# First gate of an expert, attention, expert block: operands of the gate products exchanged, first load of x in two pieces

## The chip, the cores and the metric

The kernel runs on one core of one Trainium2 chip. The time is device microseconds (us) of one execution. The engines that matter are TensorE (PE; its loads of the stationary operand are shown apart, as PEld), VectorE (DVE), ScalarE (ACT), GpSimd (POOL) and the DMA queues that SP, ACT and POOL issue to. PSUM is the eight banks into which TensorE writes.

## The reference

`x` has 2048 tokens (8 batches of 256) of 512 float32 numbers. An expert stage, an attention stage and the same expert stage again are each added to it:

```python
x = x + 0.5 * ffn(layernorm(x), gate_w, expert_w)     # gate 512 x 8, experts 8 x 512 x 512
x = x + attention(layernorm(x), ...)                  # 8 heads of 8
x = x + 0.5 * ffn(layernorm(x), gate_w, expert_w)

def ffn(x):
    gate_logits = x @ gate_w                          # 8 logits a token
    top_vals, top_idx = top_k(gate_logits, 2)
    probs = softmax(top_vals)
    return sum over the two chosen experts of probs * (x @ expert_w[e])
```

## The kernel before

All of `x` is kept on the chip in `xres`, as 16 tiles (t = 0 to 15) of 128 tokens. Each engine has a program of its own, in a fixed order written out by hand, and semaphores tie them together. The change lies in the first gate (`gate()` of TensorE, ScalarE and VectorE), which takes about the first 59 us; behind it come the first expert stage, the attention and the second gate and expert stage, each hanging on the one before.

TensorE, first gate. `turned(t)` turns tile t (four transpositions of 128x128, L1084) into PSUM bank t % 4, and ScalarE copies it to `normed_t` (L474). `products(t)` multiplies the turned tile with the gate's weights `gate_sb` (four products, L1106); the weights stand still (8 columns), the turned tile moves through (128 columns), so the logits come out with the 8 experts on the partitions, in bank 4. When four tiles (a quarter) are done, ScalarE copies the bank to `by_expert` (L483), and `logits(i)` turns them with four more small products (L1114) to tokens on the partitions, in bank 7. In front of `products(0)` stands a product that gives the mean of the gate's weights (L1123; the constant `average` stands still with 128 columns, `gate_sb` moves with 8), and VectorE subtracts that mean (L615). The order is `turned(0)`, `turned(1)`, the mean, and then for every t: `turned(t + 2)`, `products(t)`; after tile 7 `prefix(0)`, after tile 11 `inverse(0)` and `prefix(1)`, after tile 15 `inverse(1)` and `prefix(2)`, then `turn_weights` (L1072 to L1078, weights of the attention), `inverse(2)`, products that only fill time (L1090), `prefix(3)`, `inverse(3)`. `prefix` (L1157 to L1161) and `inverse` (L1170) are small float16 products of the routing.

VectorE, first gate. `scaled(q)` takes the mean and variance of quarter q (L602, L605). `choose(q)` takes the best two experts of each token out of the logits (L712 to L726; for q = 0 some memsets go ahead, L709), and releases `prefix(q)`. `place(q)` waits for `prefix(q)` and works out a place in the expert lists for each token (from L740; it ends with the arrays that `inverse(q)` reads, L779, and small sums, L785 to L790). The order is `scaled(0)`, `scaled(1)`, `choose(0)`, `scaled(2)`, `place(0)`, `scaled(3)`, `choose(1)`, `place(1)`, `choose(2)`, `place(2)`, `choose(3)`, `place(3)`, and `end()`, which writes the row numbers `row_int` (L828) by which POOL gathers the experts' rows (L375).

ScalarE, first gate, also normalises each tile (L461, four tiles behind its copies) into four buffers; SP stores them to `xn_rows` (L235), and a buffer is used again when its store has landed. POOL works out the scales of each quarter and then issues the loads of two experts' weights (L356).

Loads. SP loads `x` in four quarters of 1 MB (L225, semaphores `s_x[0]` to `s_x[3]`) and then weights of the attention; ACT loads the gate's weights (L583, `s_gw`).

Of the kernel before, what the change touches and what calls it, by code (L numbers as in the profile page):

```python
# [29 lines left out]
P = 128  # L30
BATCH, SEQ, D = 8, 256, 512
E = 8
# [30 lines left out]
def build(nc, x, wqk, bqk, wv, bv, wo, bo, gate_w, expert_w, out):  # L63
# [5 lines left out]
    with ExitStack() as ctx:  # L69
# [53 lines left out]
        row = [fbuf[:, n, :] for n in range(4)]  # L123
        y_out = [fbuf[:, 4 + n, :] for n in range(U)]
        normed = [fbuf[:, n, :] for n in (0, 1, 4, 5)]
        by_expert = fbuf[0:E, 8, :]
        average = fbuf[:, 5, 0:P]
        normed_t = [fbuf[:, n, :] for n in (2, 3, 6, 7)]
        wqk_nat, wv_nat = rwork[:, 0, :], rwork[0:HD, 2, :]
# [43 lines left out]
        s_lo_again = sem("s_lo_again")  # L173
        s_gsum, s_gc = sem("s_gsum"), sem("s_gc")
        s_natT, s_nat_sb = sem("s_natT"), sem("s_nat_sb")
        s_x = [sem(f"s_x{q}") for q in range(QUARTERS)]
        s_w = [sem(f"s_w{e}") for e in range(E)]
        s_w_hi, s_w_lo = sem("s_w_hi"), sem("s_w_lo")
# [3 lines left out]


        G = sems("gate", "bn", "stat", "eps", "rstd", "shift", "neg", "xn")
        turn = {n: sem("turn_" + n) for n in ("tr", "xt", "mm", "by_e", "logit")}
        G_store = [[sem(f"store{k}{b}") for b in range(GR)] for k in range(2)]
        R = sems("route", "step", "mask", "pref", "wexp", "same", "hot", "used", "took", "sum", "src", "off")
        F = sems("ffn", "tr", "hi", "lo", "mm", "y")
# [32 lines left out]
        @block.sync  # L221
        def _(sp):
            x_q = x_rows.rearrange("(t p) d -> p t d", p=P)
            for q in range(QUARTERS):
                sp.dma_start(xres[:, q * QT:(q + 1) * QT, :], x_q[:, q * QT:(q + 1) * QT, :]).then_inc(s_x[q], 16)  # L225
            sp.dma_start(wqk_nat, wqk).then_inc(s_nat, 16)
            sp.dma_start(wv_nat, wv).then_inc(s_nat, 16)
            sp.dma_start(wo_nat[:, :, 0:HD], wo.rearrange("(c p) j -> p c j", p=P)).then_inc(s_nat, 16)
            sp.dma_start(wo_nat[:, :, HD:HD + 1], bo.rearrange("(c p a) -> p c a", p=P, a=1),
                         allow_slow_non_contiguous=True).then_inc(s_nat, 16)  # L230

            def gate(k):
                for t in range(T):
                    sp.wait_ge(G[k]["xn"], t + 1)
                    sp.dma_start(xn_rows[t * P:(t + 1) * P, :], stored[k][t % GR]).then_inc(G_store[k][t % GR], 16)  # L235

            def scattered(k, tiles):

                for s in range(U):
                    sp.wait_ge(F_st[k][s], 16 * len(range(s, tiles, U)))  # L240

            def load_again(n):

                e = LENT + n
                sp.dma_start(w_raw[:, e * DC * D:(e + 1) * DC * D].rearrange("p (c n) -> p c n", c=DC),
                             expert_w[e].rearrange("(c p) n -> p c n", p=P)).then_inc(s_again[n], 16)

            def load_back(k, t):
                m, _ = home(k, t)
                for j in range(TOPK):  # L250
                    sp.dma_start(back[m][j], y_rows[j * TOK + t * P:j * TOK + (t + 1) * P, :]).then_inc(s_back[m][j], 16)

            def store(t):
                sp.wait_ge(C[1]["both"], t + 1)
                sp.dma_start(out_rows[t * P:(t + 1) * P, :], xres[:, t, :]).then_inc(s_out[t % QT], 16)

            def ffn(k):
                for t in range(BACKED):
                    if t % QT == 0:
                        scattered(k, E * (t // QT) + AHEAD)  # L260
                    if t >= 2:
                        sp.wait_ge(C[k]["both"], t - 1)
                    load_back(k, t)
                    if k == 1 and t >= 2:
                        store(t - 2)
                if k == 1:
                    for t in range(BACKED - 2, BACKED):
                        store(t)

            gate(0)  # L270
            ffn(0)
            scattered(0, NT)
            for t in range(BACKED, T):
                sp.wait_ge(C[0]["both"], t)
                load_back(0, t)
            gate(1)
            sp.wait_ge(R[1]["used"], QUARTERS)
            load_again(0)
            for b in range(GR):
                sp.wait_ge(G_store[1][b], 16 * (T // GR))  # L280
            load_again(1)
            sp.wait_ge(R[1]["wexp"], 1)
            load_again(2)
            ffn(1)
            scattered(1, NT)

            y_pairs = y_rows.rearrange("(j n) d -> n j d", j=TOPK)
            for b in range(QT):
                t = BACKED + b
                sp.dma_start(fbuf[:, 2 * b:2 * b + 2, :], y_pairs[t * P:(t + 1) * P]).then_inc(s_pair[b], 16)  # L290
            for t in range(BACKED, T):
                store(t)
            for b in range(QT):
                sp.wait_ge(s_out[b], 16 * QT)
# [141 lines left out]
        def _(act):  # L436
# [31 lines left out]
            def gate():  # L468

                for t in range(T):  # L470
                    act.wait_ge(turn["tr"], t + 1)
                    if t >= GR:
                        act.wait_ge(turn["mm"], t - GR + 1)
                    nc.scalar.copy(normed_t[t % GR], bank[t % GR][:]).then_inc(turn["xt"], 1)  # L474
                    if t >= GR:
                        normalised(0, t - GR)
                    if t >= T - GR and t % 2 == 0:
                        high_part(0, t % GR // 2)
                    if t % GR == GR - 1:
                        act.wait_ge(turn["mm"], t + 1)  # L480
                        if t >= GR:
                            act.wait_ge(turn["logit"], t // GR)
                        nc.scalar.copy(by_expert[:], bank[4][0:E, :]).then_inc(turn["by_e"], 1)  # L483
                for t in range(T - GR, T):
                    normalised(0, t)
                turned_weights()
                for e in range(1, IN_FFN):
                    for n in range(2):
                        high_part(e, n)
# [104 lines left out]
        def _(dve):  # L594
# [12 lines left out]
            def gate():  # L607
                choose, place, end = first_route[0:3]

                def scaled(q):  # L610
                    dve.wait_ge(s_x[q], 16)
                    stats(G[0], q * QT, QT, mv[:, q * QT:(q + 1) * QT])

                dve.wait_ge(s_gsum, 1)
                nc.vector.tensor_tensor(gate_sb, gate_sb, bank[5][:, 0:E].unsqueeze(1).broadcast_to([P, DC, E]),  # L615
                                        ALU.subtract).then_inc(s_gc, 1)
                scaled(0)
                scaled(1)
                choose(0)
                scaled(2)  # L620
                place(0)
                scaled(3)
                for q in range(1, QUARTERS):
                    choose(q)
                    place(q)
                end()
# [12 lines left out]
            def route(k):  # L639
# [49 lines left out]
                tile_8, spot, hot, lane_8 = hots[k]  # L689

                def logit(t):
                    return bank[7][:, t * E:(t + 1) * E] if k == 0 else logit_sum[:, t, :]

                def scored(table, q):
                    return bank[6] if k == 0 else bank[table[q]]
# [4 lines left out]
                def choose_top(q, b0=0, b1=QT):  # L700

                    if k == 0:
                        dve.wait_ge(turn["logit"], q + 1)
                    else:
                        dve.wait_ge(A["logit"], (q * QT + b1) // B)
                    if q == 0:
# [360 lines left out]
        def _(pe):  # L1067
# [23 lines left out]

            def gate():
                def turned(t):
                    pe.wait_ge(s_x[t // QT], 16)
                    if t >= GR:
                        pe.wait_ge(turn["xt"], t - GR + 1)
                    turn_row(bank[t % GR], xres[:, t, :]).then_inc(turn["tr"], 1)
# [1 line left out]
                def products(t):  # L1099
                    i, b = t // GR, t % GR  # L1100
                    pe.wait_ge(turn["xt"], t + 1)
                    if b == 0 and i:
                        pe.wait_ge(turn["by_e"], i)
                    for c in range(DC):
                        cols = slice(c * P, (c + 1) * P)
                        mm = nc.tensor.matmul(bank[4][0:E, b * P:(b + 1) * P], gate_sb[:, c, :], normed_t[b][:, cols],  # L1106
                                              start=(c == 0), stop=(c == DC - 1))
                    mm.then_inc(turn["mm"], 1)

                def logits(i):  # L1110

                    pe.wait_ge(turn["by_e"], i + 1)
                    for b in range(GR):
                        mm = nc.tensor.matmul(bank[7][:, bass.ds((GR * i + b) * E, E)], by_expert[:, b * P:(b + 1) * P], ident[0:E, 0:E],  # L1114
                                              start=True, stop=True)
                    mm.then_inc(turn["logit"], 1)

                prefix, inverse = first_route
                turned(0)
# [7 lines left out]
                for t in range(T):  # L1127
# [1 line left out]
                    if t + 2 < T:  # L1129
                        turned(t + 2)  # L1130
                    products(t)
                    if b == 1 and i:
                        logits(i - 1)
                    if b == 3 and i >= 2:
                        inverse(i - 2)
                    if b == 3 and i:
                        prefix(i - 1)
                logits(T // GR - 1)
                turn_weights()
                inverse(QUARTERS - 2)  # L1140
                pe.wait_ge(s_w_hi, 1)
# [245 lines left out]
```

## Time and profile before

| | us |
|---|---|
| median of 3 runs | 535.56 (535.47 to 535.85) |
| profiled execution, its own time | 535.37 |
| span of its trace | 533.6 |

The span counts from the first to the last instruction of the trace; 1.8 us of the execution's own time lie outside it. PE is busy for 92% of the span, DVE 54%, ACT 41%, POOL 40%. Places in the trace are given in us from the start of the span.

### The profile page before, as it was taken

Reading aid. Unit: us, or ns where it says so; the run is one execution under the profiler, and the core shown is the slowest. Engines: PE = TensorE matmul, PEld = TensorE weight load, DVE = VectorE, ACT = ScalarE, POOL = GpSimd, SP = SyncE. Lnnn points to the kernel's source line nnn. Section 1 sums busy time; section 2 is a strip of 40 time slices with the busy share of each in tenths; the row PEclk is TensorE's granted clock in tenths of the full one; section 3 lists DMA queues with packets and bytes.
Section 4 is the critical chain, followed back from the end, with each engine's and each line's share of the span. In section 5 each row is a group of like instructions: output and inputs, shape, how many; then the busy total and the mean of one; then the engine's idle time right before and its main releaser. Section 6 shows DMA issues by size and latency. Waiting matters only on the chain.

```text
span 533.6 us, 8750 instructions
## 1 busy us (share of the span) xinstructions
PE 488.7 (92%) x2626; PEld 358.0 (67%) x2627; DVE 286.4 (54%) x827; ACT 217.2 (41%) x384; POOL 215.2 (40%) x265
## 2 busy tenths in 40 slices
PE   4989799999999998999999999999599999999980
PEld 3657678888888876555665555455378888888860
DVE  2487896223444556655685676658627222526254
ACT  2477374333333343464465464443123333333320
POOL 6440457666666631401101100000247665667530
PEclk9997999999999999999999999999879999999995
DMA  8997245448685620110101001002564447778656
GB/s 248 358 396 307 66 133 178 158 160 267 214 273 180 200 85 0 41 40 1 61 20 41 20 21 41 20 21 79 207 208 158 162 165 237 268 260 299 236 185 236
DMA packets 36318, 83.36 MB, mean 156 GB/s; under 512 B 7003, under 2 KB 7003, under 8 KB 36288
## 3 DMA queue, kind: packets, MB, share of 16 engines
q0 software_dynamic: 14720, 45.73, 25.9%
q1 hardware_dynamic: 21040, 37.23, 20.0%
q8 instruction: 16, 0.26, 0.2%
q14 instruction: 14, 0.11, 0.1%
q10 hardware_dynamic: 528, 0.02, 0.1%
HBM read 53.59 MB, written 33.03 MB: 162 GB/s over the span
## 4 chain that ended last, share of the span: by engine, by line
PE 84%; DVE 8%; DMA 2%; issue 2%; ACT 1%; POOL 1%; POOLq 0%; DVEq 0%; ACTq 0%; SPq 0%
PE bank L1198 14%; PE bank L1200 13%; PE bank L1199 13%; PE bank L1250 12%; PE bank L1084 9%; PE bank L1229 6%; PE bank L1317 5%; PE bank L1264 2%; PE bank L1106 2%; PE bank L1223 2%; PE bank L1090 2%; DMA fbuf<-xn_rows,row_int 1%; DVE xres L889 1%; PE bank L1170 1%; DVE bstat L602 1%
## 5 line engine op out<-in xcount | busy, mean ns | idle before, releaser
L1198 PE MATMUL bank<-w_hi,rbuf 128*128 x312 | 130.3, 418 | 0.9 <-DVE rbuf L863 0.8
L863 DVE TENSOR_TENSOR rbuf<-bank,rbuf 128x512 fp32r<-128x512 f32 x78 | 53.9, 691 | 140.8 <-ACT rbuf L496 140.7
L1199 PE MATMUL bank<-w_lo,rbuf 128*128 x312 | 123.4, 395 | 0.0
L1200 PE MATMUL bank<-w_hi,rbuf 128*128 x312 | 123.4, 395 | 0.0
L375 POOL DMA_INDIRECT fbuf<-xn_rows,row_int x78 | 78.8, 1010 | 82.0 <-ACT fbuf L502 39.0
L502 ACT COPY fbuf<-bank 128x512 f32<-128x512 f32 x78 | 45.8, 587 | 160.8 <-PE bank L1200 160.8
L381 POOL DMA_INDIRECT y_rows<-fbuf,row_int x78 | 89.3, 1145 | 37.9 <-issue 20.9
L906 DVE TENSOR_REDUCE rmax<-bank 128x2 f32<-128x512 f32 x64 | 43.2, 688 | 51.6 <-PE bank L1229 51.2
L1250 PE MATMUL bank<-fbuf,vaug 128*32 128x256 f32 x256 | 66.8, 384 | 4.0 <-POOL vaug L420 2.6
L1200 PEld LDWEIGHTS bank<-w_hi,rbuf 128*128 128x128 f32 x312 | 58.9, 189 | 14.3
L1198 PEld LDWEIGHTS bank<-w_hi,rbuf 128*128 128x128 f32 x312 | 59.0, 189 | 12.0 <-issue 1.4
L1199 PEld LDWEIGHTS bank<-w_lo,rbuf 128*128 128x128 f32 x312 | 59.1, 189 | 10.6
L1084 PE MATMUL bank<-ident,fbuf 128*128 128x128 f32 x376 | 57.6, 277 | 8.5 <-DMA fbuf<-xn_rows,row_int 8.2
L1084 PEld LDWEIGHTS bank<-ident,fbuf 128*128 128x128 f32 x376 | 46.3, 142 | 23.5 <-issue 12.0
L550 ACT ACTIVATE fbuf<-bank 128x512 f32<-128x512 f32 x64 | 37.5, 597 | 54.3 <-PE bank L1229 53.7
L496 ACT CAST rbuf<-bank 128x512 fp32r<-128x512 f32 x78 | 46.0, 589 | 21.9 <-PE bank L1084 21.9
L889 DVE SCALAR_TENSOR_TENSOR xres<-fbuf,w_tok,xres 128x512 f32<-128x512 f32 x52 | 38.5, 747 | 11.7 <-DMA fbuf<-y_rows 9.9
L1250 PEld LDWEIGHTS bank<-fbuf,vaug 128*32 128x32 f32 x256 | 22.9, 109 | 26.8 <-POOL vaug L420 4.3
L1229 PE MATMUL bank<-rbuf 32*128 32x256 f32 x256 | 36.1, 320 | 1.0 <-ACT rbuf L573 1.0
L1229 PEld LDWEIGHTS bank<-rbuf 32*128 32x128 f32 x256 | 22.9, 183 | 20.5 <-issue 11.5
L420 POOL COPY vaug<-fbuf 128x128 f32<-128x128 f32 x8 | 2.3, 292 | 76.3 <-PE bank L1229 75.7
L1090 PE MATMUL bank<-w_hi 128*128 128x512 f32 x86 | 27.3, 464 | 0.0
(214 smaller groups left out, 539.9 us busy)
## 6 DMA issues: line engine op xcount, KB each, us to landing
fbuf<-y_rows SPq DMA_DIRECT2D x44, 256.0 KB, 3.5
w_raw<-in_L_ffn_expert_w POOLq DMA_DIRECT2D x8, 1024.0 KB, 10.3
xres<-in_L_attn_x SPq DMA_DIRECT2D x4, 1024.0 KB, 11.3
xn_rows<-fbuf SPq DMA_DIRECT2D x16, 256.0 KB, 6.8
xn_rows<-w_raw SPq DMA_DIRECT2D x16, 256.0 KB, 2.0
out<-xres SPq DMA_DIRECT2D x16, 256.0 KB, 4.4
o_t<-y_rows SPq DMA_DIRECT2D x12, 256.0 KB, 5.6
w_raw<-in_L_ffn_expert_w SPq DMA_DIRECT2D x3, 1024.0 KB, 5.4
```

The costliest lines, as they stand in the source:

```text
L375: nc.gpsimd.indirect_dma_start(out=row[g % U], out_offset=None, in_=xn_rows, in_offset=bass.IndirectOffsetOnAxis(ap=row_int[:, g:g + 1], a ...
L381: nc.gpsimd.indirect_dma_start(out=y_rows, out_offset=bass.IndirectOffsetOnAxis(ap=row_int[:, NT + g:NT + g + 1], axis=0), in_=y_out[g % U ...
L496: nc.scalar.copy(xt_hi[s], bank[s][:]).then_inc(F[k]["hi"], 1)
L502: nc.scalar.copy(y_out[s], bank[U + s][:]).then_inc(F[k]["y"], 1)
L863: nc.vector.tensor_tensor(xt_lo[s], bank[s][:], xt_hi[s].bitcast(F32), ALU.subtract).then_inc(F[k]["lo"], 1)
L889: nc.vector.scalar_tensor_tensor(out=tile(t), in0=rows, scalar=w_tok[:, j, t:t + 1], in1=tile(t), op0=ALU.mult, op1=ALU.add).then_inc(C[k] ...
L1084: mm = nc.tensor.transpose(o[:, c * P:(c + 1) * P], src[:, c * P:(c + 1) * P], ident[:])
L1198: nc.tensor.matmul(bank[U + s][:], xt_hi[s][:, cols], w_hi[:, w_cols(off, c)], start=(c == 0), stop=False)
L1199: nc.tensor.matmul(bank[U + s][:], xt_hi[s][:, cols], w_lo[:, w_cols(off, c)], start=False, stop=False)
L1200: mm = nc.tensor.matmul(bank[U + s][:], xt_lo[s][:, cols], w_hi[:, w_cols(off, c)], start=False, stop=(c == DC - 1))
L1229: mm = nc.tensor.matmul(o[:, b * SEQ:(b + 1) * SEQ], stationary[r:r + KR, s, b * P:(b + 1) * P], moving[r:r + KR, s, :], start=True, stop= ...
L1250: mm = nc.tensor.matmul(bank[2][r:r + KR, at:at + SEQ], vaug[odd][:, kb, h, :], probs[h % 2][:, kb * SEQ:(kb + 1) * SEQ], start=(kb == 0), ...
```

## The change

The turned tile becomes the operand that stands still (128 columns), and the gate's weights move through (8 columns). The logits then come out with the tokens on the partitions at once, so the copy `by_expert` on ScalarE and the products `logits(i)` on TensorE go, with their semaphores. The logits of quarters 0 and 2 go to bank 7, of quarters 1 and 3 to bank 4. `choose(q)` waits for the products of its last tile. The first quarter of `x` is loaded by two DMAs of two tiles each; `turned(0)` and `turned(1)` wait for the first one alone.

```diff
-            for q in range(QUARTERS):
+            for t, landed in ((0, s_first), (B, s_x[0])):
+                sp.dma_start(xres[:, t:t + B, :], x_q[:, t:t + B, :]).then_inc(landed, 16)
+            for q in range(1, QUARTERS):
                 sp.dma_start(xres[:, q * QT:(q + 1) * QT, :], x_q[:, q * QT:(q + 1) * QT, :]).then_inc(s_x[q], 16)
...
-                    if t % GR == GR - 1:
-                        act.wait_ge(turn["mm"], t + 1)
-                        if t >= GR:
-                            act.wait_ge(turn["logit"], t // GR)
-                        nc.scalar.copy(by_expert[:], bank[4][0:E, :]).then_inc(turn["by_e"], 1)
...
                 def scaled(q):
+                    if q == 0:
+                        dve.wait_ge(s_first, 16)
                     dve.wait_ge(s_x[q], 16)
...
-                    return bank[7][:, t * E:(t + 1) * E] if k == 0 else logit_sum[:, t, :]
+                    return bank[(7, 4)[t // QT % 2]][:, t * E:(t + 1) * E] if k == 0 else logit_sum[:, t, :]
...
                     if k == 0:
-                        dve.wait_ge(turn["logit"], q + 1)
+                        dve.wait_ge(turn["mm"], QT * (q + 1))
...
                 def turned(t):
-                    pe.wait_ge(s_x[t // QT], 16)
+                    pe.wait_ge(s_first if t < B else s_x[t // QT], 16)
...
                     pe.wait_ge(turn["xt"], t + 1)
-                    if b == 0 and i:
-                        pe.wait_ge(turn["by_e"], i)
                     for c in range(DC):
                         cols = slice(c * P, (c + 1) * P)
-                        mm = nc.tensor.matmul(bank[4][0:E, b * P:(b + 1) * P], gate_sb[:, c, :], normed_t[b][:, cols],
+                        mm = nc.tensor.matmul(bank[(7, 4)[i % 2]][:, t * E:(t + 1) * E], normed_t[b][:, cols], gate_sb[:, c, :],
                                               start=(c == 0), stop=(c == DC - 1))
                     mm.then_inc(turn["mm"], 1)
-
-                def logits(i):
-
-                    pe.wait_ge(turn["by_e"], i + 1)
-                    for b in range(GR):
-                        mm = nc.tensor.matmul(bank[7][:, bass.ds((GR * i + b) * E, E)], by_expert[:, b * P:(b + 1) * P], ident[0:E, 0:E],
-                                              start=True, stop=True)
-                    mm.then_inc(turn["logit"], 1)
...
-                    if b == 1 and i:
-                        logits(i - 1)
...
-                logits(T // GR - 1)
```

TensorE's order from `products(3)` to `products(5)` before (a row gives line, form, the operand that moves and then the one that stands still, and the output's shape; a float32 product is one row here and two in the trace):

```order
L1106 MATMUL bank4<-fbuf,wqkv 8x128 x4
L1084 MATMUL bank2<-ident,xres 128x128 x4
L1106 MATMUL bank4<-fbuf,wqkv 8x128 x4
L1084 MATMUL bank3<-ident,xres 128x128 x4
L1106 MATMUL bank4<-fbuf,wqkv 8x128 x4
L1114 MATMUL bank7<-ident,fbuf 128x8 x4
```

The same place now, where the transpositions stand in L1083 and the products in L1103:

```order
L1103 MATMUL bank7<-wqkv,fbuf 128x8 x4
L1083 MATMUL bank2<-ident,xres 128x128 x4
L1103 MATMUL bank4<-wqkv,fbuf 128x8 x4
L1083 MATMUL bank3<-ident,xres 128x128 x4
L1103 MATMUL bank4<-wqkv,fbuf 128x8 x4
```

The products have exchanged their operands and go to two banks, and the four products of `logits(0)` are gone; the transpositions stand where they stood.

ScalarE's order around the end of the first quarter before (the semaphores for which a row waits stand in brackets; `turn_tr` counts turned tiles, `turn_mm` tiles whose products are done):

```order
L474 COPY fbuf<-bank3 128x512 [waits turn_tr]
L483 COPY fbuf<-bank4 8x512 [waits turn_mm]
L474 COPY fbuf<-bank0 128x512 [waits turn_mm,turn_tr]
L461 ACTIVATE fbuf<-xres,shifts,rstd 128x512 [waits gate0_neg]
L474 COPY fbuf<-bank1 128x512 [waits turn_mm,turn_tr]
```

And now:

```order
L476 COPY fbuf<-bank3 128x512 [waits turn_tr]
L476 COPY fbuf<-bank0 128x512 [waits turn_mm,turn_tr]
L463 ACTIVATE fbuf<-xres,shifts,rstd 128x512 [waits gate0_neg]
L476 COPY fbuf<-bank1 128x512 [waits turn_mm,turn_tr]
```

The copy of the logits, which waited for the last products of the quarter ahead of the copy of the next tile, is gone.

## Rows read from the trace of the kernel before

**Rows 1.** Waits up to 62 us: who waited for whom, us in total, times, longest.
```profile
POOL fbuf L375 <- DVE row_int L828: 20.2, 1, 20.2
```

**Rows 2.** Chain of work that ended last, up to 62 us: start, us, what.
```profile
6.60 1.93 PE bank L1084 x8
8.53 1.51 PE bank L1123 x8
10.36 1.09 PE bank L1084 x4
...
58.57 0.20 DVE row_int L828
```

**Rows 3.** Timeline, DVE: start, us, line, operation, output<-input, count [idle before, releaser].
```profile
22.99 0.16 DVE L709 MEMSET o_t<- 128x8 f32 x7 [7.21 <-PE bank L1114]
...
27.27 0.16 DVE L740 TENSOR_TENSOR o_t<-bank,o_t 128x32 f32<-128x32 f32 x1
...
36.55 0.19 DVE L726 TENSOR_TENSOR o_t<-o_t 128x32 f16<-128x32 f32 x1
...
37.19 0.19 DVE L740 TENSOR_TENSOR o_t<-bank,o_t 128x32 f32<-128x32 f32 x1 [0.45 <-PE bank L1161]
...
42.83 0.39 DVE L712 MAX8 o_t<-bank 128x8 f32<-128x8 f32 x4 [0.56 <-PE bank L1114]
...
44.21 0.19 DVE L726 TENSOR_TENSOR o_t<-o_t 128x32 f16<-128x32 f32 x1
...
45.53 0.19 DVE L740 TENSOR_TENSOR o_t<-bank,o_t 128x32 f32<-128x32 f32 x1 [1.12 <-PE bank L1161]
```

**Rows 4.** Timeline, PE (after the operation: stationary rows*columns, then the moving operand).
```profile
8.32 1.71 PE L1123 MATMUL bank<-wqkv,fbuf 128*128 128x8 f32 x8
...
15.02 0.66 PE L1084 MATMUL bank<-ident,xres 128*128 128x128 f32 x4
15.60 1.04 PE L1106 MATMUL bank<-fbuf,wqkv 128*8 128x128 f32 x8
...
45.42 1.05 PE L1114 MATMUL bank<-ident,fbuf 8*128 8x8 f32 x8
...
47.87 0.94 PE L1078 MATMUL bank<-wqkv,rwork 128*65 128x9 f32 x8
49.80 0.81 PE L1170 MATMUL bank<-rwork 128*128 128x39 f16 x8 [0.99 <-DVE rwork L779]
...
52.27 0.25 PE L1157 MATMUL bank<-o_t,before 128*128 128x32 f16 x1
...
52.44 0.25 PE L1161 MATMUL bank<-o_t,ones 128*128 128x8 f16 x4
```

**Rows 5.** Stretches of 1 us: busy us by engine, granted clock, DMA share, GB/s.
```profile
46.00:47.00 1.00, 1.00 (x10) 0.81 (x9) 0.83 (x5) 0.72 (x1) 0.00 (x0) 1.00 1.02 397
47.00:48.00 1.00, 1.00 (x12) 0.93 (x11) 0.85 (x5) 0.26 (x2) 0.00 (x0) 0.96 1.03 399
48.00:49.00 1.00, 0.81 (x9) 0.71 (x7) 0.90 (x5) 0.65 (x1) 0.00 (x0) 0.50 0.86 332
```

**Rows 6.** Stretches of 1 us at the start, same columns as Rows 5.
```profile
2.00:3.00 1.00, 0.00 (x0) 0.00 (x0) 0.00 (x0) 0.61 (x1) 0.94 (x4) 1.00 0.47 156
3.00:4.00 1.00, 0.00 (x0) 0.00 (x0) 0.00 (x0) 0.00 (x0) 0.64 (x4) 1.00 0.92 336
4.00:5.00 1.00, 0.00 (x0) 0.00 (x0) 0.00 (x0) 0.00 (x0) 0.77 (x5) 1.00 1.08 376
5.00:6.00 1.00, 0.00 (x0) 0.00 (x0) 0.00 (x0) 0.00 (x0) 0.72 (x5) 1.00 1.47 310
```

**Rows 7.** Load of the first quarter of x (L225, issued at 0.80 us).
```profile
DMA to landing us min/median/max: 5.7/5.7/5.7
```

**Rows 8.** Load of the gate's weights (L583, issued at 0.80 us).
```profile
DMA to landing us min/median/max: 5.8/5.8/5.8
```

**Rows 9.** Timeline, ACT: the normalising of the last tile.
```profile
49.48 0.82 ACT L461 ACTIVATE fbuf<-xres,shifts,rstd 128x512 f32<-128x512 f32 x1 [0.83 <-DMA xn_rows<-fbuf]
```

More of the change, by code:

```diff
@@ L125, in build @@
         normed = [fbuf[:, n, :] for n in (0, 1, 4, 5)]
-        by_expert = fbuf[0:E, 8, :]
         average = fbuf[:, 5, 0:P]
@@ L175, in build @@
         s_natT, s_nat_sb = sem("s_natT"), sem("s_nat_sb")
+        s_first = sem("s_first")
         s_x = [sem(f"s_x{q}") for q in range(QUARTERS)]
@@ L184, in build @@
         G = sems("gate", "bn", "stat", "eps", "rstd", "shift", "neg", "xn")
-        turn = {n: sem("turn_" + n) for n in ("tr", "xt", "mm", "by_e", "logit")}
+        turn = {n: sem("turn_" + n) for n in ("tr", "xt", "mm")}
         G_store = [[sem(f"store{k}{b}") for b in range(GR)] for k in range(2)]
```

## Prediction

> **What bounds the kernel now.** The waits come first: POOL stands for 20.2 us until VectorE writes `row_int`, and only then gathers the first expert rows [rows 1]. `row_int` is written at 58.57 us [rows 2], and everything behind the gate hangs on it, so the change is worth what it moves that moment. Next, the chain up to 62 us: it begins on TensorE with the first two turned tiles, the mean of the gate's weights, and tile 2 at 10.36 [rows 2]. From 22.99 on it runs through VectorE, which had stood 7.21 us for `logits(0)` [rows 3]. VectorE's order is then `choose(0)`, `scaled(2)`, `place(0)` at 27.27, `scaled(3)`, `choose(1)`, ending at 36.74, `place(1)` at 37.19, `choose(2)`, ending at 44.40 after a wait of 0.56, and `place(2)` at 45.53 after a wait of 1.12 [rows 3]. TensorE must deliver `prefix(q)` ahead of each `place(q)`, in its written order: eight tiles ahead of `prefix(0)`, four more and `inverse(0)` ahead of `prefix(1)`, the rest and `inverse(1)` ahead of `prefix(2)`. In the kernel before it mostly keeps up. The sum below asks at these three places which of the two ends last.
>
> **Start.** By 4.0 us the DMA had moved 0.49 MB, by 5.5 us about 1.02 MB, the size of the first quarter [rows 6], which landed at 0.80 + 5.7 = 6.5, some 1.0 later [rows 7]. Half of it, by the same lag, lands at about 5.0; it can't land before 4.0, and at worst lands at 6.5 as before. Two turned tiles take 1.93 [rows 2], so they end at 6.95; the gate's weights land at 6.6 [rows 8], the mean takes 1.51, and tile 2 followed its end (8.53 + 1.51) by 0.32 [rows 2]. Tile 2 starts at 8.8 instead of 10.36; bounds 8.4 (the gate's weights decide) and 10.4. VectorE's extra wait is for the second half, under the mean. SP's extra issue delays later quarters that are wanted after 11 us; no row charges it.
>
> **The products.** At the upper clock the exchange costs nothing: a tile's products took 1.04, and four float32 products with 128 columns standing and 8 moving, `logits`, took 1.05 [rows 4]. The Trainium skill, page "TensorE: Matmul & The Clock Gate", section "LDWEIGHTS (loading the stationary operand)", puts a load at its columns divided by 1.2 ns; as an estimate from that page, 128 columns instead of 8 would cost 0.1 us for each of eight loads and 0.8 us a tile, 13 us over the gate. The trace disagrees for these pairs: the loads lie under the moving operand, and the sum goes by the rows.
>
> **The clock.** TensorE starts at its lower level (1.2 GHz): the transpositions of the first tiles take 0.24 each by the chain [rows 2], against 0.16 at 15.02 [rows 4]. (The column of the granted clock reads 1.00 there, so I go by durations.) The stretch from 6.60 to 10.04 was transpositions and the mean's products, 128 columns standing and 8 moving, with the engine never idle, and the next transpositions, at 10.36, still took 1.09 for four. The stretch behind it held transpositions and products with 128 moving columns, and at 15.02 four transpositions took 0.66: the engine was at 2.4 GHz. The reverse stands at 45.42: `logits(3)` with 8 moving columns, then `turn_weights`, that is transpositions and products with 9 moving columns [rows 4]. TensorE was busy throughout 46 to 48, and the granted clock went from 1.00 through 0.96 to 0.50 [rows 5]. The changed gate consists of just this mix: four transpositions and eight instructions with 8 moving columns a tile. Both stretches of it in the trace ended at the lower level, so I forecast that the gate stays at 1.2 GHz up to the filling products behind it.
>
> **A tile at the lower level.** Transpositions: 0.97 (half of 1.93) to 1.09 [rows 2]; I take 1.00. Products: the mean's four are of the new form and took 1.51 by the chain [rows 2], 1.71 from first start to last end [rows 4]; I take 1.55, nearer the chain, as the loads can again begin under the transpositions. A tile costs 2.55 (bounds 2.48 and 2.80). At the upper level it was about 1.6: 0.58 from 15.02 to 15.60, then 1.0 [rows 4]. `prefix` takes 0.42 (52.27 to 52.69) and `inverse` 0.81 at the lower level [rows 4].
>
> **The sum.** Tiles 0 to 7 end at 8.8 + 8 x 2.55 = 29.2. `choose(0)` could start after the fourth tile, at 19.0, 4.0 earlier than now, and VectorE is through with `scaled(2)` 4.3 later (22.99 to 27.27), at 23.3; but then it stands, since `prefix(0)` ends at 29.6. `place(0)` starts at 29.7: 2.4 late. `choose(1)` ends 9.47 behind that (27.27 to 36.74 now), at 39.2. TensorE ends tiles 8 to 11 at 29.6 + 10.2 = 39.8, `inverse(0)` at 40.6, `prefix(1)` at 41.05: `place(1)` at 41.1, 3.9 late. From there to the end of `choose(2)` VectorE needs 44.40 - 37.19 - 0.56 = 6.65 [rows 3], to 47.75; TensorE has two tiles to turn and four to multiply, 2.0 + 6.2, then `inverse(1)` and `prefix(2)`, 1.23: to 50.5. `place(2)` starts at 50.55 instead of 45.53: 5.0 late. Both times TensorE is last. Behind this place VectorE's work is the same and covers `turn_weights`, so `row_int` comes 5.0 late too. Profiled execution: 535.37 + 5.0 = 540.4; the median stands 0.19 above it, so 540.5.
>
> With 8.4 and 2.48 the sum gives 3.5 late (539.1), with 8.8 and 2.80 about 8.9 (544.3). If later changes of the clock, whose places depend on when work arrives, fall elsewhere, I allow 1.5 either way.
>
> **What costs nothing.** ScalarE loses four copies and the block that held the next tile's copy; at 2.55 a tile it has time for a copy and a normalising. The stores go out earlier, and the last normalising, now at 49.48 [rows 9], would be done ahead of a `row_int` at 63.6. In PSUM the two banks give each quarter another place, and `choose(1)` reads bank 4 before TensorE, held at `prefix(1)`, writes it again.
>
> **The rivals.**
> *The upper level as now (faster).* The clock rises after some tiles and holds, since the engine is nowhere idle for long. The Trainium skill, same page, section "What's actually happening", says that activity releases a throttle that is the default; taken as "a busy engine gets the full clock", that is this rival, and the trace at 46 to 48 us speaks against that reading. Two tiles at 2.55, then 1.6 each: the fourth tile ends at 17.1, the eighth at 23.5, `place(0)` starts at 23.9, 3.4 early; `choose(1)` ends at 33.4, behind TensorE (31.1 with `inverse(0)`), and `place(1)` starts near 33.8, also 3.4 early; then the waits of 0.56 and most of 1.12 go, as `logits(2)` is gone from TensorE: about 4.8 early, 530.7. It decides if the level rises before tile 4 and stays.
> *A clock that changes on the way.* Lower up to tile 7 and upper behind it: `place(0)` 2.4 late, the rest on VectorE's time, less 1.5 of waits, 0.9 late; upper up to tile 7 and lower behind it: about 1.1 early. 534.5 to 536.5.
> *The first piece comes no earlier,* its packets sharing the engines with the rest, while the clock stays low: start 10.4 instead of 8.8, 1.6 more, 542.1. Against it: the DMA engines moved the quarters in the order of issue. This lies inside the forecast's range.
>
> **Numbers.** About 1 us, 0.2%, is what the measurement can tell from no change. Forecast with the low clock 0.83, 0.10 of it with the late first piece; upper clock 0.09; changing clock 0.08, of which 0.05 within 0.2%, 0.02 above, 0.01 below. So faster 0.10, same 0.05, slower 0.85. The forecast's own range with the allowance is 537.6 to 545.8; I take 536.5 to 544.5, which takes in the upper end of the changing clock and leaves out the sum of all worst terms.
>
> **What would show it.** Products of about 1.5 to 1.7 and transpositions of 1.0 to 1.1 a tile through the gate; tile 2 near 8.8; VectorE waiting for `prefix(0)` about 6 us, and shorter for the next two; `place(2)` near 50.5 and `row_int` near 63.6. Transpositions of 0.66 from the third tile on would make it wrong, and so would products at the lower level well under 1.5.

## The result and the profile after

| us | before | after |
|---|---|---|
| median, range, runs | 535.51 (535.26 to 535.85), 4 | 546.15 (542.98 to 552.54), 4 |
| profiled execution, its own time | 535.37 | 542.98 |
| span of its trace | 533.6 | 540.9 |
| `row_int` written, from the start of the span | 58.57 | 65.22 |
| from there to the end of the span | 475.0 | 475.7 |

The changed kernel is slower: the ratio of the times is 1.0166, with a 95% interval of 1.0121 to 1.0211 (the ratio leaves disturbed executions out, so it lies below the quotient of the medians). Measured once more in a later series it took 540.1 against 536.25, a ratio of 1.006 (1.0011 to 1.0108); that run is the last experiment below. In the profiled execution the loss sits in the gate: `row_int` comes 6.65 later, and the rest of the span is 0.7 longer.

POOL's wait for `row_int`, 20.2 before [rows 1], and the longest waits that the prediction did not have, in the waits of the kernel after up to 70 us (who waited for whom, us in total, times, longest):

```profile
POOL fbuf L377 <- DVE row_int L827: 26.0, 1, 26.0
...
ACT fbuf L463 <- DMA xn_rows<-fbuf: 13.7, 5, 8.9
...
PE bank L1103 <- ACT fbuf L476: 3.3, 1, 3.3
```

TensorE's timeline of the kernel after (start, us, line, operation, operands with the stationary shape, count, and in brackets the idle time ahead), which answers to [rows 2, 4]:

```profile
4.60 1.94 PE L1083 MATMUL bank<-ident,xres 128*128 128x128 f32 x8 [4.60 <-POOL expo L318]
6.33 1.71 PE L1112 MATMUL bank<-wqkv,fbuf 128*128 128x8 f32 x8
8.37 1.09 PE L1083 MATMUL bank<-ident,xres 128*128 128x128 f32 x4 [0.33 <-issue]
9.25 1.71 PE L1103 MATMUL bank<-wqkv,fbuf 128*128 128x8 f32 x8
10.82 1.09 PE L1083 MATMUL bank<-ident,xres 128*128 128x128 f32 x4
...
30.66 1.09 PE L1083 MATMUL bank<-ident,xres 128*128 128x128 f32 x4
35.04 1.88 PE L1103 MATMUL bank<-wqkv,fbuf 128*128 128x8 f32 x8 [3.28 <-ACT fbuf L476]
```

Tile 2 starts at 8.37, 2.0 earlier than before. From there a tile takes 2.45 (8.37 to 10.82), and four transpositions take 1.09 at the start and still at 30.66; before, they took 0.66 from 15.02 to 37. So the engine stayed at 1.2 GHz. It was not short of work up to tile 9. Here is one of its stretches in the kernel after (columns as in [rows 5]):

```profile
13.00:14.00 1.00, 1.00 (x6) 1.00 (x7) 1.00 (x3) 0.00 (x0) 1.00 (x2) 1.00 1.06 391
```

Products and loads of the stationary operand are both busy for the whole microsecond. (The clock column stands at 1.00 here as it did at the start of the kernel before; the durations show the level.)

VectorE's timeline of the kernel after, which answers to [rows 3]:

```profile
18.40 0.16 DVE L708 MEMSET o_t<- 128x8 f32 x7 [3.92 <-PE bank L1103]
...
28.38 0.19 DVE L739 TENSOR_TENSOR o_t<-bank,o_t 128x32 f32<-128x32 f32 x1 [5.63 <-PE bank L1147]
...
42.67 0.19 DVE L739 TENSOR_TENSOR o_t<-bank,o_t 128x32 f32<-128x32 f32 x1 [5.07 <-PE bank L1147]
...
51.81 0.19 DVE L739 TENSOR_TENSOR o_t<-bank,o_t 128x32 f32<-128x32 f32 x1 [2.56 <-PE bank L1147]
...
65.22 0.18 DVE L827 TENSOR_SCALAR row_int<-vaug 128x39 int32<-128x39 f32 x1
```

`choose(0)` starts 4.6 earlier, and then VectorE stands three times for a prefix from TensorE: `place(0)` is 1.1 late against before, `place(1)` 5.5, `place(2)` 6.3. Most of the step from 1.1 to 5.5 has another cause than TensorE's own pace. It is in ScalarE's timeline:

```profile
24.22 0.58 ACT L476 COPY fbuf<-bank 128x512 f32<-128x512 f32 x1 [1.16 <-PE bank L1083]
33.70 0.81 ACT L463 ACTIVATE fbuf<-xres,shifts,rstd 128x512 f32<-128x512 f32 x1 [8.90 <-DMA xn_rows<-fbuf]
34.42 0.56 ACT L476 COPY fbuf<-bank 128x512 f32<-128x512 f32 x1
```

and in the chain that ended last (start, us, what):

```profile
15.72 17.89 DMA xn_rows<-fbuf
...
35.04 1.88 PE bank L1103 x8
```

ScalarE wants to normalise tile 4 into the buffer of tile 0, whose store was issued at 15.72 and landed only 17.89 later. ScalarE stands 8.90 for it, behind that stands its copy of the turned tile 9, and TensorE's `products(9)` stand 3.28 for the copy. The landing is late for the reason in the DMA queues. First SP's timeline after (its DMA issues), then before, then the issues that matter in both kernels (KB each, median us from issue to landing), then POOL's first loads of experts' weights.

```profile
9.45 2.54 SPq L231 DMA_DIRECT2D rwork<-in_L_attn_Wo_b  x1
15.72 7.68 SPq L237 DMA_DIRECT2D xn_rows<-fbuf  x4
```
```profile
9.49 2.44 SPq L229 DMA_DIRECT2D rwork<-in_L_attn_Wo_b  x1
20.03 3.87 SPq L235 DMA_DIRECT2D xn_rows<-fbuf  x4
```

After:

```profile
rwork<-in_L_attn_Wo_b SPq DMA_DIRECT2D x1, 2.0 KB, 22.2
```
```profile
12.94 1.63 POOL L358 DMA_DIRECT2D w_raw<-in_L_ffn_expert_w  x2
```

Before:

```profile
rwork<-in_L_attn_Wo_b SPq DMA_DIRECT2D x1, 2.0 KB, 10.1
```
```profile
14.93 1.63 POOL L356 DMA_DIRECT2D w_raw<-in_L_ffn_expert_w  x2
```

The load of `bo`, 2 KB scattered number by number over 128 partitions, is issued at 9.45 in both. Before, it landed at 9.49 + 10.1 = 19.6, ahead of the first store. After, it landed at 9.45 + 22.2 = 31.65, and the store of tile 0, in the same queue behind it, at 33.6. What moved in between is POOL: the split load lets VectorE's statistics of the first quarter, and with them POOL's scales, end earlier, so the first loads of 1 MB of experts' weights are issued 2.0 earlier, while SP's small loads are still out. That this order is the cause is what the first three experiments, the fifth and the last test.

### The profile page after: what moved, and what is told of

The parts are those of the page before. It is cut to its first block, busy times and chain, and to the rows that moved or that the text cites. A ratio compares the mean times of both kernels' runs of the same rounds, so it can differ in the third digit from the quotient of the medians.

```text
span 540.9 us, 8678 instructions
## 1 busy us (share of the span) xinstructions
PE 498.6 (92%) x2594; PEld 377.0 (70%) x2595; DVE 286.2 (53%) x827; ACT 215.5 (40%) x380; POOL 216.0 (40%) x265
## 4 chain that ended last, share of the span: by engine, by line
PE 85%; DMA 6%; DVE 4%; issue 2%; ACT 1%; POOL 1%; POOLq 0%; DVEq 0%; ACTq 0%; SPq 0%
PE bank L1184 14%; PE bank L1186 14%; PE bank L1185 13%; PE bank L1236 11%; PE bank L1083 10%; PE bank L1215 6%; PE bank L1303 5%; DMA xn_rows<-fbuf 3%; PE bank L1089 3%; PE bank L1103 3%; PE bank L1250 2%; PE bank L1209 2%; DMA fbuf<-xn_rows,row_int 1%; DVE xres L888 1%; PE bank L1156 1%
## 5 line engine op out<-in xcount | busy, mean ns | idle before, releaser
L1083 PE MATMUL bank<-ident,fbuf 128*128 128x128 f32 x376 | 58.5, 280 | 8.8 <-DMA fbuf<-xn_rows,row_int 8.6
L1083 PEld LDWEIGHTS bank<-ident,fbuf 128*128 128x128 f32 x376 | 47.1, 143 | 24.2 <-issue 12.6
L1103 PEld LDWEIGHTS bank<-wqkv,fbuf 128*128 128x128 f32 x128 | 29.0, 333 | 3.7 <-ACT fbuf L476 3.7
```

The lines of the kernel that those rows point to most:

```text
L1083: mm = nc.tensor.transpose(o[:, c * P:(c + 1) * P], src[:, c * P:(c + 1) * P], ident[:])
L1103: mm = nc.tensor.matmul(bank[(7, 4)[i % 2]][:, t * E:(t + 1) * E], normed_t[b][:, cols], gate_sb[:, c, :], start=(c == 0), stop=(c == DC - 1))
```

## The experiments

Two causes were open: the clock (theory one: TensorE stays at the lower level because of the form of the products) and the late store (theory two: the split brings POOL's loads ahead of the landing of `bo`). The rivals were that the lower clock came with the split or the earlier start, and that the store is late by chance.

### The operands alone

From the changed kernel, the split is taken out.

```diff
-            for t, landed in ((0, s_first), (B, s_x[0])):
-                sp.dma_start(xres[:, t:t + B, :], x_q[:, t:t + B, :]).then_inc(landed, 16)
-            for q in range(1, QUARTERS):
+            for q in range(QUARTERS):
...
-                    pe.wait_ge(s_first if t < B else s_x[t // QT], 16)
+                    pe.wait_ge(s_x[t // QT], 16)
```

> The exchanged operands with the first quarter of x loaded in one piece again. In the changed kernel the store of tile 0 took 17.9 us to land (8.1 before) and held ScalarE and then TensorE for 3.3 us. Theory: that comes from the split, which lets POOL issue the first experts' loads at 12.94 instead of 14.93, ahead of the end of the small loads of bo on SP's queue; the exchanged operands alone cost only the lower clock. Then here: TensorE at the lower level (a tile 2.45 us) from a start at 10.36, no long wait of ScalarE for a store, place(0) at 30.4, place(1) at 41.2, place(2) near 50, time 539 to 541. Rival, the new operands bring the late store themselves (stores are issued earlier and collide with the weights): the store of tile 0 again takes about 17 us, place(2) beyond 52, 543 or more.

Measured: 542.73 (539.99 to 543.64, 4 runs) against 536.03 (12 runs), ratio 1.0106 (1.0053 to 1.0158). TensorE's timeline of this kernel:

```profile
10.28 1.09 PE L1078 MATMUL bank<-ident,xres 128*128 128x128 f32 x4 [0.33 <-issue]
...
37.47 1.10 PE L1078 MATMUL bank<-ident,xres 128*128 128x128 f32 x4
```

and VectorE's:

```profile
50.07 0.19 DVE L734 TENSOR_TENSOR o_t<-bank,o_t 128x32 f32<-128x32 f32 x1 [2.41 <-PE bank L1142]
...
63.38 0.18 DVE L822 TENSOR_SCALAR row_int<-vaug 128x39 int32<-128x39 f32 x1
```

The exchange alone keeps the lower level through the gate, with the start at 10.28 as before, and `place(2)` is 4.5 late. `bo` landed after 10.3 and TensorE never waited for a copy. So the lower clock belongs to the exchange, and the late store does not. POOL's loads were on their way here too (from 14.85) when the store of tile 0 was issued at 17.63, yet the stores issued up to 23 us landed after 6.8 to 7.5. So large loads under way do not by themselves make a store as late as 17.9. In the three traces in which `bo` took 20 us or more (the changed kernel, its repeat below and the split alone), the store of tile 0 landed 0.5 to 2.0 behind `bo`. The rest of the span took 477.5, 2.5 more than before; that part was not expected, and its cause stays open.

### The split alone

From the kernel before, only the load is split.

```diff
-            for q in range(QUARTERS):
+            for t, landed in ((0, s_first), (B, s_x[0])):
+                sp.dma_start(xres[:, t:t + B, :], x_q[:, t:t + B, :]).then_inc(landed, 16)
+            for q in range(1, QUARTERS):
...
-                    pe.wait_ge(s_x[t // QT], 16)
+                    pe.wait_ge(s_first if t < B else s_x[t // QT], 16)
```

> The kernel before with nothing but the first quarter of x loaded in two pieces. Theory of the late store: TensorE starts 2 us earlier and runs at the upper level as before, but the experts' loads go out 2 us earlier, bo lands near 31 us, the first stores near 33, ScalarE's copy of tile 9 waits for them, products of tile 9 start near 34.5 instead of 27.2, place(1) is 2 to 3 us late: 537 to 539, slower than before. Rival, the earlier start is simply passed on: 533.5, and the first store takes 8 to 10 us.

Measured: 545.24 (539.86 to 547.6, 4 runs), ratio 1.018 (1.0122 to 1.0239). An earlier start alone makes the kernel slower. `bo` took 20.4 to land; ScalarE stood 5.31 for a store, and TensorE's timeline has:

```profile
13.02 0.66 PE L1089 MATMUL bank<-ident,xres 128*128 128x128 f32 x4
...
26.15 0.66 PE L1089 MATMUL bank<-ident,xres 128*128 128x128 f32 x4
31.78 1.87 PE L1111 MATMUL bank<-fbuf,wqkv 128*8 128x128 f32 x8 [4.97 <-ACT fbuf L477]
```

The clock had risen by 13.02 as in the kernel before; then TensorE stood 4.97 for the copy of tile 9, and the granted clock fell in that wait, as the stretches of this kernel show:

```profile
26.00:27.00 1.00, 0.81 (x7) 0.42 (x4) 0.83 (x5) 0.00 (x0) 0.92 (x2) 1.00 1.03 410
28.00:29.00 1.00, 0.00 (x0) 0.00 (x0) 0.93 (x5) 0.00 (x0) 1.00 (x2) 0.95 1.01 406
30.00:31.00 1.00, 0.00 (x0) 0.00 (x0) 0.93 (x4) 0.56 (x1) 0.00 (x0) 0.50 1.02 397
```

`row_int` came at 62.31, 3.7 late, although the gate began 2 us earlier. Theory two holds: the split brings the late store. Its price here is larger than expected (`place(1)` 4.1 late instead of 2 to 3), since the fall of the clock comes on top. The traced execution, of 539.86, was the shortest of the four; what the others, of 543.24 to 547.6, lost beyond it no trace shows.

### The changed kernel, with POOL held back

POOL waits for SP's four loads of attention weights, `bo` among them, before it issues the first loads of experts' weights.

```diff
                 gate_scales(0, q, QT)
+                if q == 0:
+                    pool.wait_ge(s_nat, 16 * 4)
                 load_expert(2 * q)
```

> The changed kernel, and POOL issues the first experts' loads only when the four loads of the attention's weights have landed. Theory of the late store: bo lands near 15 to 20 us, the store of tile 0 lands before tile 9 needs it, the wait of 3.3 us on TensorE is gone, the gate runs at 2.45 us a tile: place(0) 28.4, place(1) 39.2, place(2) 48.0, time 538 to 539.5. Rival, the DMA engines are simply full and the store lands late whatever the order: products of tile 9 again near 35, time near 543.

Measured: 540.97 (538.47 to 549.32, 9 runs), ratio 1.0078 (1.0045 to 1.0112). `bo` landed after 10.0. POOL's and VectorE's timelines:

```profile
19.57 1.62 POOL L358 DMA_DIRECT2D w_raw<-in_L_ffn_expert_w  x2 [6.52 <-DMA rwork<-in_L_attn_Wo_b]
```
```profile
28.43 0.19 DVE L741 TENSOR_TENSOR o_t<-bank,o_t 128x32 f32<-128x32 f32 x1 [5.63 <-PE bank L1149]
...
39.08 0.19 DVE L741 TENSOR_TENSOR o_t<-bank,o_t 128x32 f32<-128x32 f32 x1 [1.43 <-PE bank L1149]
...
48.23 0.19 DVE L741 TENSOR_TENSOR o_t<-bank,o_t 128x32 f32<-128x32 f32 x1 [2.43 <-PE bank L1149]
...
61.28 0.18 DVE L829 TENSOR_SCALAR row_int<-vaug 128x39 int32<-128x39 f32 x1
```

Moving POOL's loads behind `bo` takes the late store away: `place(0)` stays at 28.4, `place(1)` falls from 42.67 to 39.08 and `row_int` from 65.22 to 61.28. In the first trace of the changed kernel the late store was thus worth 3.9, and what is left, 2.7 over before, fits the clock (4.8 with the old start, in the first experiment) less the 2 us of earlier start. The gain is read from these places in the trace; in the time it does not show, with a median of 540.97 here and of 546.15 and 540.1 in the two series of the changed kernel. The profiled execution took 544.93, as its rest of the span was 481.6; TensorE ran at the lower level there from 357 to 375, which the changed kernel did not:

```profile
357.00:358.00 1.00, 1.00 (x5) 0.67 (x5) 0.10 (x1) 0.00 (x0) 0.00 (x0) 0.52 0.00 0
366.00:367.00 1.00, 1.00 (x10) 0.71 (x10) 0.48 (x4) 0.00 (x0) 0.00 (x0) 0.50 0.67 254
```

### POOL held back, and products added to TensorE's work

To the last kernel come 54 float16 products of 384 moving columns, ahead of the products of each tile, into columns of the bank that nothing reads.

```diff
+                    if t == 0:
+                        pe.wait_ge(s_lanes, 2)
+                    for _ in range(6 if t < 2 else 3):
+                        nc.tensor.matmul(bank[(7, 4)[i % 2]][:, P:D], ones[:], rwork[:, 6, 0:(D - P) // 2].bitcast(F16), start=True, stop=True)
                     pe.wait_ge(turn["xt"], t + 1)
```

> As the run with the wait, and ahead of each tile's products six (tiles 0 and 1) or three (the others) float16 products with 384 moving columns, whose results nobody reads, in the free columns of the logits' bank: 54 in all. Theory of the clock, that the mix of transpositions and 8 moving columns keeps TensorE at 1.2 GHz: with the added products it rises within the first four to six tiles, four transpositions then take 0.66 instead of 1.09, a tile near 2.05 with the added work; place(0) near 29.5, place(2) near 48.5, time 537.5 to 540, no more than the run without them. Rival, the 1.09 and 1.7 a tile come from loading 128 columns for every product and not from the clock: each added product costs its full time, transpositions stay at 1.09, place(2) near 62, time above 550.

Measured: 542.11, 543.18, 558.61 and 559.53; the spread gives no ratio. The profiled execution was the one of 542.11. Its TensorE timeline:

```profile
14.07 1.09 PE L1085 MATMUL bank<-ident,xres 128*128 128x128 f32 x4
16.88 1.22 PE L1109 MATMUL bank<-wqkv,fbuf 128*128 128x8 f32 x8
17.95 0.63 PE L1085 MATMUL bank<-ident,xres 128*128 128x128 f32 x4
18.91 0.95 PE L1109 MATMUL bank<-wqkv,fbuf 128*128 128x8 f32 x8
19.72 0.63 PE L1085 MATMUL bank<-ident,xres 128*128 128x128 f32 x4
...
38.60 1.09 PE L1085 MATMUL bank<-ident,xres 128*128 128x128 f32 x4
```

With added work the clock rose by 17.95, and the very same transpositions took 0.63 instead of 1.09, the same products 0.95 instead of 1.71. A tile took 1.77 with the additions in it, 0.7 less than without. So the exchanged products are not slow in themselves: they are slow because the clock does not rise in a gate that consists of them. The gain did not last. TensorE stood 1.77 for VectorE's `choose(1)` ahead of `prefix(1)`, the clock fell again (38.60), and `place(2)` came at 51.39, not the 48.5 expected. Two executions, near 559, lie above the 550 of the rival in the expectation, and they were not traced. An estimate from rows: the first six additions took 1.89 at the lower level (10.61 to 12.50), so 54 of them 17, and 541 without them would become 558. The clock may thus never have risen in these two; no trace shows it.

In the same rows eight loads and products follow each other in 0.81 (18.91 to 19.72), 0.10 each. The Trainium skill, page "TensorE: Matmul & The Clock Gate", section "LDWEIGHTS (loading the stationary operand)", gives 128 columns divided by 1.2, so 0.107 us a load: the trace comes near that number, but as the whole of such a pair, and not as something on top of the moving columns. At the lower level a pair took 0.20 (9.25 to 10.82 for eight, in the changed kernel), twice as much.

### The operands of before, with the split and POOL held back

The edits are to the kernel before.

```diff
-            for q in range(QUARTERS):
+            for t, landed in ((0, s_first), (B, s_x[0])):
+                sp.dma_start(xres[:, t:t + B, :], x_q[:, t:t + B, :]).then_inc(landed, 16)
+            for q in range(1, QUARTERS):
...
                 gate_scales(0, q, QT)
+                if q == 0:
+                    pool.wait_ge(s_nat, 16 * 4)
...
-                    pe.wait_ge(s_x[t // QT], 16)
+                    pe.wait_ge(s_first if t < B else s_x[t // QT], 16)
```

> The kernel before with its old operands, the split load, and POOL's wait for the attention's weights ahead of the first experts' loads. If the late store was all that kept the split alone from paying (there: 5.0 us of waiting at tile 9), the 2 us of earlier start reach row_int: place(0) near 25.3 instead of 27.27, no wait of more than 1.5 us for the copy of tile 9, row_int near 56.6, time 533 to 534 in an execution without added low clock behind the gate. Rival: POOL's wait, which held the experts' loads to 19.6 us in the run with the new operands, makes the stores or the experts the new late ones: row_int 58.5 or later, 535.5 or more.

Measured: 534.38 (532.93 to 546.5, 11 runs) against 536.25 (27 runs), ratio 0.9952 (0.9907 to 0.9997). `bo` landed after 9.7. VectorE's timeline:

```profile
43.96 0.19 DVE L747 TENSOR_TENSOR o_t<-bank,o_t 128x32 f32<-128x32 f32 x1 [1.13 <-PE bank L1168]
...
57.04 0.18 DVE L835 TENSOR_SCALAR row_int<-vaug 128x39 int32<-128x39 f32 x1
```

`place(2)` and `row_int` are each about 1.5 earlier than before [rows 3], so the split is worth 1.5 when its side effect is taken away, where alone it cost 3.7. This version is ahead of the kernel before by half a per cent, with an interval that nearly reaches 1, and of the changed kernel (540.1 in the same series).

### The same, with the turning products earlier

To the last kernel: `logits(i)` stands ahead of the first products of the next quarter, and `prefix(i)` one tile earlier.

```diff
-                    products(t)
-                    if b == 1 and i:
+                    if b == 0 and i:
                         logits(i - 1)
+                    products(t)
+                    if b == 2 and i:
+                        prefix(i - 1)
                     if b == 3 and i >= 2:
                         inverse(i - 2)
-                    if b == 3 and i:
-                        prefix(i - 1)
```

> As the run with the old operands, the split and the wait, and in TensorE's order logits(i) one tile earlier (ahead of the next quarter's first products) and prefix(i) one tile earlier. What the change wanted, logits sooner, without giving up the 128 moving columns. If VectorE's chain from choose(0) on is what bounds the gate at the upper clock: choose(0) near 18 instead of 22.99, place(0) near 23, place(1) near 33, row_int 54 to 55.5, time 530 to 533. Rival: ScalarE's copies wait for the stores (1.9 us a tile in the kernel before) and bound TensorE instead; prefix(1) then comes no sooner than 36, row_int 56.5 or later, no better than the run without the new order.

Measured: 534.39 (532.92 to 540.91, 11 runs), ratio 0.996 (0.9917 to 1.0002). `row_int` came at 54.33, 4.2 ahead of before and as expected, but the time missed the 530 to 533 and shows nothing over the last kernel. In the profiled execution, of 537.66, the rest of the span took 481.6 instead of 475. TensorE was at the lower level in two stretches, from 312 to 320 and from 353 to 361, in which the last kernel's trace reads 1.00. From the second:

```profile
356.00:357.00 1.00, 1.00 (x4) 0.44 (x4) 0.87 (x6) 0.58 (x1) 0.00 (x0) 0.50 0.00 0
```

The clock column adds up to 6.8 us at half speed in each, so about 3.4 lost in each, which accounts for the trace; whether the other executions lose the same way, and why the clock falls there, stays open.

### The changed kernel once more

Nothing is edited.

> The changed kernel once more, for its spread: its four runs lay between 542.98 and 552.54, those of the kernel before between 535.26 and 535.85 at that time and between 534.39 and 547.65 later. If the gate costs the same each time (row_int at 65.2) and the spread comes from the clock behind it, row_int lies within 0.5 us of 65.2 here too and the rest, 475.7 us to the end of the span, varies with the granted clock of the stretches from 67 to 73 and from 355 to 402 us. Rival: the late store itself varies, and row_int with it by several us.

Measured: 540.1 (538.71 to 547.98, 10 runs) against 536.25, ratio 1.006 (1.0011 to 1.0108). The late store is there again, but smaller: `bo` took 20.3, ScalarE stood 6.8 for the store of tile 0, and `products(9)` waited 1.19. TensorE's and VectorE's timelines:

```profile
32.95 1.88 PE L1103 MATMUL bank<-wqkv,fbuf 128*128 128x8 f32 x8 [1.19 <-ACT fbuf L476]
```
```profile
49.74 0.19 DVE L739 TENSOR_TENSOR o_t<-bank,o_t 128x32 f32<-128x32 f32 x1 [2.57 <-PE bank L1147]
...
62.94 0.18 DVE L827 TENSOR_SCALAR row_int<-vaug 128x39 int32<-128x39 f32 x1
```

`place(0)` repeats to 0.01 (28.39), so the clock's part is stable; `row_int` differs by 2.3 from the first trace, and 2.1 of it stands already where `products(9)` start, behind the landing of one store. The expectation that `row_int` repeats missed.

## Why the prediction had the sign and the clock right, and where it failed

**The start.** Forecast 8.8, measured 8.37: the first half of `x` landed 3.7 after its issue, not about 4.2, and the gate's weights 3.8 after theirs instead of 5.8 [rows 8], so they no longer held the mean. From 4.60 the terms ran as forecast: 1.94, 1.51 and 0.33. The lower bound was 8.4. The rival by which the first piece comes no earlier is refuted.

**The clock.** This step was right, and by itself it makes the kernel slower (`row_int` 4.8 late with the operands alone). The two stretches of the old kernel that ended at the lower level [rows 2, 4, 5] did show what a whole gate of such work does; the run with the operands alone and the run with added products show it on the chip. The rival with the upper level is refuted: no transposition of the gate took 0.66. The sentence of the Trainium skill, page "TensorE: Matmul & The Clock Gate", section "What's actually happening", that activity releases the throttle does not hold here in the reading "a busy engine gets the full clock": TensorE was busy for the whole of 13 to 14 us, and its transpositions took 1.09.

**A tile.** Forecast 2.55 (bounds 2.48 and 2.80), measured 2.45, that is 0.95 and 1.51 by the chain: I had taken 1.00 and 1.55, and the lower bound with 0.97 was too high as well. At the upper level the prediction let the products cost nothing, because "the loads lie under the moving operand". The size was near, the reason was not: eight pairs with 8 moving columns took 0.81 (18.91 to 19.72 with added work), with 128 moving columns 0.97 (15.60 to 16.57 before), so the moving operand hardly sets their time.

**The sum.** The terms alone gave `place(0)` at 29.7, `place(1)` at 41.1, `place(2)` at 50.55. The run with POOL held back, which has the clock and the start but not the late store, shows 28.43, 39.08 and 48.23. So the sum was 2.3 too long by its own terms: 0.4 from the start, 0.9 from the tiles (0.6 for the first eight and 0.4 for the next four, while the rest took 8.3 where 8.2 was charged), 0.4 from `inverse`, charged twice at 0.81, which took 0.62 and 0.64 by the chain, and 0.6 from `prefix`, charged three times at 0.42, which took about 0.21. TensorE was last at all three places, as forecast.

**The step that failed** is in "what costs nothing": "The stores go out earlier". They do, at 15.72 instead of 20.03, and I took that as harmless. It asked nothing about what stood ahead of them in SP's queue. The load of `bo` was still out, POOL's loads of experts' weights now came before it had landed, and the stores stood behind it: 17.9 us to land, 8.9 on ScalarE, 3.3 on TensorE, 3.6 at `place(2)` (51.81 against 48.23). The two misses partly cancel: 2.3 too much against 3.9 too little in the first trace, and against 1.7 too little in the second (62.94 against 61.28). That 63.6 for `row_int` lies between the two traces (65.22 and 62.94) is luck, and not because each step held. The prediction also wrote of SP's extra issue "no row charges it"; the charge came through POOL instead, which the split lets go earlier by 2.0 and which the prediction never followed.

That POOL's loads and SP's stores meet has a rule beside it: the Trainium skill, page "DMA: Bandwidth & Descriptors", section "Issuing engines are not separate DMA queues", says that DMAs of the scalar, sync and gpsimd engines run on the same 16 engines and interleave. The trace agrees: the same load of 2 KB on SP's queue landed after 10.1 with POOL's loads at 14.93 and after 22.2 with them at 12.94.

**The time.** 540.5 was forecast, with 536.5 to 544.5. The first series measured 546.15, above the range, and by its ratio 1.0166 x 535.51 = 544.4, at the upper end; the later one 540.1 with its ratio of 1.006, close to the forecast, for which the cancelling misses are in part to thank. The rest of the span was 0.7 longer in the first trace and 1.0 in the second (476.0), within the allowance of 1.5, but 2.5 longer with the operands alone and 6.6 longer in two other traces of this study, in which the clock fell where the others read 1.00 (at 357 us in one, at 312 and 353 in the other). That scatter between executions is larger than the allowance, which was put in without a row behind it, and its cause stays open.

## What to carry to other kernels

Before operands are exchanged, look in the old trace for a stretch made of the new mix and read its clock from durations: in this gate a TensorE that was busy for whole microseconds stayed at half speed, and rose only when other products were added. When something starts earlier, follow every engine that is released by it to its DMA queue, and ask which small loads are still out and which stores stand behind them. A buffer that comes free by a store belongs in the sum even if the store's engine is idle.

## What the hardware showed that was not expected

A load of 2 KB, scattered number by number, took 10 us to land beside large loads issued later and 20 to 22 us beside large loads issued 2 us earlier, and the stores behind it in the queue landed only after it. The column of the granted clock reads 1.00 through the whole gate of the changed kernel although the durations are those of the lower level (transpositions of 1.09 against 0.66 for four). Far behind the gate the clock fell in some executions and not in others: from 357 to 375 us in one, whose span behind `row_int` was 5.9 longer than the changed kernel's.
